# Table of all tokens and spread own rows by transfers, rank sums in four column tiles, an earlier load of rows, new orders

**Profiler page.** One profiled execution on the slowest core, in us unless ns is written; L12 is line 12 of the kernel. 1 busy time (PEld: TensorE's weight loads), 2 busy tenths in 40 slices (PEclk: granted clock), 3 DMA queues, 4 the chain that ended last, 5 costly groups with the idle time before them and its releaser, 6 DMA issues.

```text
span 111.0 us, 1935 instructions; the slowest of 8 cores (109.1 to 111.0 us)
## 1 busy us (share of the span) xinstructions
PE 98.8 (89%) x621; PEld 64.7 (58%) x621; DVE 72.9 (66%) x258; ACT 57.8 (52%) x137; POOL 34.0 (31%) x48
## 2 busy tenths in 40 slices
PE   0199398999999997999999999999998989899991
PEld 0145253436642753355449787787896757477990
DVE  3452867997589886498689465779585615855531
ACT  4231134972676247533978979800885255773220
POOL 6336499359973700000006423008300000000000
PEclk9999859999999999999999999999999999999999
DMA  2889999999600000000000000000000000000001
GB/s 58 172 214 272 286 287 358 333 305 236 239 19 0 0 0 0 0 9 0 0 0 0 0 6 3 0 0 3 0 0 0 6 0 0 0 6 0 0 0 47
DMA packets 3289, 7.94 MB, mean 72 GB/s; under 512 B 528, under 2 KB 1328, under 8 KB 3152
## 3 DMA queue, kind: packets, MB, share of 16 engines
q1 hardware_dynamic: 3280, 7.82, 24.6%
HBM read 7.69 MB, written 0.13 MB: 70 GB/s over the span
## 4 chain that ended last, share of the span: by engine, by line
PE 76%; DVE 10%; DMA 7%; issue 2%; SPq 2%; ACT 2%; DVEq 0%
PE bank L974 8%; DMA X<-in_x 7%; PE bank L774 5%; PE bank L844 5%; PE bank L957 5%; PE bank L1021 5%; PE bank L855 4%; PE bank L1048 4%; PE bank L778 4%; PE bank L868 4%; PE bank L755 3%; PE bank L879 3%; PE bank L799 3%; PE bank L749 3%; PE bank L806 3%; PE bank L991 2%
## 5 line engine op out<-in xcount | busy, mean ns | idle before, releaser
L1173 DVE TENSOR_REDUCE mx<-bank 128x16 f32<-128x512 f32 x18 | 12.0, 688 | 5.2 <-PE bank L778 5.1
L399 POOL TENSOR_SCALAR XN<-X,mv,rstd 128x128 f32<-128x128 f32 x16 | 12.7, 808 | 7.3 <-ACT rstd L544 4.2
L380 POOL TENSOR_SCALAR PX<-P 128x512 f32<-128x512 f32 x4 | 6.3, 1590 | 27.1 <-DVE P L1240 24.6
L974 PE MATMUL bank<-wdn,MID 128*128 128x256 f32 (+1 forms) x48 | 11.4, 382 | 0.0
L749 PE MATMUL bank<-W,XN 128*128 128x128 f32 x22 | 5.3, 333 | 5.5 <-DVE XN L399 5.5
L974 PEld LDWEIGHTS bank<-wdn,MID 128*128 128x128 f32 (+1 forms) x48 | 8.7, 190 | 1.1
L577 ACT ACTIVATE PT<-bank 128x512 f32<-128x512 f32 x16 | 8.4, 604 | 1.6 <-PE bank L806 1.6
L778 PE MATMUL bank<-W,shift 128*128 128x512 bf16 x18 | 7.5, 419 | 1.3 <-DVE shift L1165 1.3
L774 PE MATMUL bank<-KR,QR 128*128 128x512 f32 x16 | 8.5, 560 | 0.0
L749 PEld LDWEIGHTS bank<-W,XN 128*128 128x128 f32 x22 | 3.4, 164 | 7.7 <-DMA W<-in_w 5.0
L1255 DVE SCALAR_TENSOR_TENSOR beats<-PRW,P,W 128x256 bf16<-128x256 f32 x16 | 7.0, 498 | 1.0 <-ACT PRW L651 1.0
(11 more groups left out here) (191 smaller groups left out, 214.4 us busy)
## 6 DMA issues: line engine op xcount, KB each, us to landing
XBT<-in_x_t SPq DMA_DIRECT2D x4, 256.0 KB, 10.6
wdn<-in_w_down SPq DMA_DIRECT2D x1, 1024.0 KB, 16.2
W<-in_w SPq DMA_DIRECT2D x1, 848.0 KB, 12.1
X<-in_x SPq DMA_DIRECT2D x3, 256.0 KB, 8.7
wup<-in_w_up SPq DMA_DIRECT2D x1, 682.0 KB, 9.6
wdn<-in_w_dn SPq DMA_DIRECT2D x1, 576.0 KB, 18.0
wup<-in_w_up SPq DMA_DIRECT2D x1, 576.0 KB, 18.8
W<-in_w SPq DMA_DIRECT2D x1, 432.0 KB, 6.6
```

The source lines that it names most:

```text
L399: eng.tensor_scalar(out_rows, rows, mv[:, t, 0:1], rstd[:, t:t + 1], ALU.subtract, ALU.mult)\
L974: ins = pe.matmul(bank[k][:, 2 * D * (g % 2):2 * D * (g % 2) + 2 * D], MID[0:rows_in, NF * g + f, 128 * j:128 * j + 128], wdn[0:rows_in, f ...
L1173: dve.tensor_reduce(mx[:, at, :], bank[k][:].rearrange("p (h k) -> p h k", h=H), AX_X, ALU.max)\
```

**Timings so far.**

| | us |
|---|---|
| time, median of 3 runs | 112.01 (111.96 to 112.3) |
| the profiled execution's own time | 112.88 |
| its span, slowest core (all cores) | 111.0 (109.1 to 111.0) |
| busy TensorE | 98.8 |
| busy VectorE | 72.9 |
| busy ScalarE | 57.8 |
| busy GpSimd | 34.0 |

**Computes.**

```python
x = x + tanh(g_xattn[0]) * attention(layernorm(x), ctx, mask0)      # (4, 512, 128), 32 keys a batch, 16 heads
x = x + tanh(g_ffn[0]) * ffn0(layernorm(x))
x = x + tanh(g_xattn[1]) * attention1(ctx, layernorm(x), mask1)
x = x + tanh(g_ffn[1]) * ffn1(layernorm(x))                          # 16 routed experts, 4 a token, and 2 shared

def ffn0(x):                                                         # 8 experts, 2 share one W_up
    xf = x.reshape(2048, 128)
    Sm = softmax(xf @ Wr + br)                                       # (2048, 8)
    G_t, idx_t = top_k(Sm.T, 256)                                    # each expert takes the best 256 of ALL tokens
    tokens = xf[idx_t.T]
    mid = silu(einsum('keh,ehf->kef', tokens, W_up[group]) + b_up[group])
    out = einsum('kef,efh->keh', mid, W_down) + b_down
    return zeros_like(xf).at[idx].add(G[..., None] * out)
```

**Patch.** The probabilities of the first three batches are transposed by expert (PP: one transpose a batch, 32 rows of 128), copied by ScalarE, stored to a tensor in HBM, and read back with broadcast reads: PRW once (the own 256 tokens, all partitions, 1 MB) and a quarter of TAB for each of the three batches (256 KB each). Only the last batch's quarter is still made by transposes (TT:0:3). GpSimd no longer spreads the first three batches. The rank sums go to four 32-row column tiles after a product with zeros that opens the bank. The masking weights are split in two parts, and the rows of the second batch are loaded between them. On GpSimd a LayerNorm tile adds the negated mean and multiplies, and the first unit's tiles move there. All orders are written anew.

```diff
@@ -36,7 +36,7 @@
 NG_OWN = 128 // E0
 GT = OWN // NG_OWN
 
-P_SCALE, LEAST_P = 2.0 ** 64, 2.0 ** -66
+P_SCALE, LEAST_P, MOST_P = 2.0 ** 64, 2.0 ** -66, 2.0 ** 65
 
 BELOW_ONE = 1.0 - 2.0 ** -24
 
...
 BITS16 = ("mask_rows", "shift_rows", "ident16", "max_rows", "gate_rows", "expert", "same_expert", "band", "tie_break")
-W_PARTS = [W_COLS[_n][0] for _n in ("ident", "mask_rows", "wo0", "tie_break", "wk1")] + [NW]
-EARLY, MASKING, PROJECT, CHOICE, LAYER1 = range(5)
+W_PARTS = [W_COLS[_n][0] for _n in ("ident", "mask_rows", "shift_rows", "wo0", "tie_break", "wk1")] + [NW]
+EARLY, MASKING, VALUES, PROJECT, CHOICE, LAYER1 = range(6)
 
 S0, S1, S2, S3, TP, PQ, PV, SU = range(8)
...
@@ -84,39 +84,38 @@
 
 ORDER = {
     "tensor": """
-        LN:0:0 K:0:0 ID:4:4 Q:0:0 LN:0:1 V:0:0 SM:0:0 Q:0:1 SM:1:0 SM:2:0 LN:0:2 SM:3:0 Q:0:2 NT:0:0 S:0:0
-        SH:0:0 WR:0:0 SM:0:1 SM:1:1 SU:0:0 WR:1:0 SM:3:1 PV:0:0 SM:2:1 OX:0:0 LN:0:3 O:0:0 NT:0:1 S:0:1 LN:0:4
-        SH:0:1 Q:0:3 WQ:1:0 SU:0:1 SM:0:2 SM:1:2 PV:0:1 PR:0:0 SM:2:2 SM:3:2 OX:0:1 O:0:1 NT:0:2 S:0:2 SH:0:2
-        LN:1:0 PR:1:0 Q:0:4 SU:0:2 SM:0:3 SM:1:3 PV:0:2 SM:2:3 SM:3:3 OX:0:2 O:0:2 NT:0:3 S:0:3 SH:0:3 PR:2:0
-        SU:0:3 PV:0:3 PR:3:0 UP0:0:0 UP0:1:0 OX:0:3 O:0:3 UP0:2:0 UP0:3:0 RK:0:0 UP0:4:0 UP0:5:0 TT:0:0 DN:4:0
-        TT:0:1 DN:0:0 UP0:6:0 TT:0:2 UP0:7:0 UP0:8:0 TT:0:3 UP0:9:0 RT:0:0 UP0:10:0 UP0:11:0 DN:2:0 F1:0:0
-        DN:5:0 K:1:0 DN:6:0 DN:1:0 KW:1:0 F2:0:0 DN:3:0 DN:7:0 Z:0:0 Z:1:0 XT2:0:0 WR:2:0 LN:2:0 V:1:0 SM:4:0
-        XT2:0:1 ST:1:0 LN:2:1 RX:0:0 SM:4:1 NT:1:0 ST:1:1 NT:1:1 SH:1:0 WR:3:0 SH:1:1 SU:1:0 SU:1:1 PV:1:0
-        PV:1:1 RX:0:1 O:1:0 O:1:1 ID:0:12 LN:3:0 UP1:0:0 TG:0:0 LN:3:1 UP1:1:0 SG:0:0 SG:1:0 UP1:2:0 UP1:3:0
-        UP1:4:0 DN1:0:0 UP1:0:1 TG:0:1 SG:2:0 DN1:4:0 SG:3:0 UP1:1:1 UP1:2:1 SG:1:1 SG:0:1 DN1:2:0 UP1:3:1
-        DN1:0:1 DN1:1:0 DN1:3:0 UP1:4:1 SG:2:1 SG:3:1 DN1:1:1 DN1:4:1 DN1:2:1 DN1:3:1""",
+        ID:4:10 LN:0:0 K:0:0 Q:0:0 LN:0:1 SM:0:0 Q:0:1 SM:1:0 SM:2:0 WR:0:0 SM:3:0 LN:0:2 V:0:0 NT:0:0 Q:0:2
+        S:0:0 SH:0:0 LN:0:3 SM:0:1 SM:1:1 SU:0:0 PV:0:0 WR:1:0 SM:3:1 SM:2:1 OX:0:0 O:0:0 NT:0:1 S:0:1 SH:0:1
+        Q:0:3 LN:0:4 SU:0:1 SM:0:2 SM:1:2 PP:0:0 PV:0:1 SM:2:2 SM:3:2 OX:0:1 O:0:1 NT:0:2 S:0:2 SH:0:2 Q:0:4
+        SU:0:2 SM:0:3 SM:1:3 PV:0:2 LN:1:0 SM:3:3 SM:2:3 OX:0:2 O:0:2 NT:0:3 S:0:3 SH:0:3 WQ:1:0 SU:0:3 PV:0:3
+        OX:0:3 UP0:0:0 UP0:1:0 UP0:2:0 O:0:3 RK:0:0 DN:4:0 PP:0:1 PP:0:2 UP0:4:0 UP0:3:0 DN:0:0 RT:0:0 UP0:5:0
+        TT:0:3 UP0:6:0 UP0:7:0 DN:1:0 UP0:8:0 UP0:9:0 UP0:10:0 UP0:11:0 F1:0:0 DN:2:0 K:1:0 DN:6:0 DN:5:0 KW:1:0
+        F2:0:0 DN:3:0 DN:7:0 Z:0:0 Z:1:0 XT2:0:0 WR:2:0 LN:2:0 V:1:0 XT2:0:1 SM:4:0 LN:2:1 ST:1:0 NT:1:0 SM:4:1
+        SH:1:0 ST:1:1 NT:1:1 SU:1:0 SH:1:1 PV:1:0 WR:3:0 RX:0:0 SU:1:1 PV:1:1 RX:0:1 O:1:0 O:1:1 ID:0:12 LN:3:0
+        LN:3:1 UP1:0:0 TG:0:0 UP1:1:0 SG:0:0 SG:1:0 UP1:2:0 UP1:3:0 DN1:0:0 UP1:4:0 SG:3:0 DN1:1:0 DN1:4:0
+        SG:2:0 UP1:0:1 TG:0:1 UP1:1:1 DN1:3:0 SG:0:1 UP1:2:1 SG:1:1 DN1:2:0 SG:2:1 DN1:0:1 UP1:3:1 UP1:4:1
+        DN1:2:1 SG:3:1 DN1:1:1 DN1:4:1 DN1:3:1""",
     "scalar": """
-        RS:0:0 GT:0:0 XT:0:0 RS:0:1 QR:0:0 RS:0:2 QR:0:1 QT:0:1 XT:0:2 QR:0:2 NT:0:0 QT:0:2 EX:0:0 EX:1:0 EX:2:0
-        EX:3:0 RS:0:3 SU:0:0 RS:0:4 XT:0:3 NT:0:1 RS:1:0 EX:0:1 EX:1:1 EX:2:1 EX:3:1 RE:0:0 SU:0:1 QT:0:3 PR:0:0
-        NT:0:2 RS:1:1 EX:0:2 PR:1:0 EX:1:2 EX:2:2 EX:3:2 SU:0:2 QT:0:4 XT:1:0 NT:0:3 RS:1:2 EX:0:3 EX:1:3 EX:2:3
-        EX:3:3 PR:2:0 SU:0:3 PR:3:0 RE:1:2 UP0:0:0 UP0:1:0 UP0:2:0 UP0:3:0 RS:1:3 RK:0:0 TT:0:0 RE:3:3 UP0:4:0
-        UP0:5:0 TT:0:1 UP0:6:0 TT:0:2 UP0:7:0 UP0:8:0 UP0:9:0 TT:0:3 RT:0:0 UP0:10:0 UP0:11:0 KW:1:0 BD:0:0
-        BD:1:0 RS:2:0 XT2:0:0 XT:2:0 RS:2:1 XT2:0:1 XT:2:1 NT:1:0 NT:1:1 EX1:0:0 EX1:0:1 SU:1:0 SU:1:1 RS:3:0
-        RS:3:1 GA:0:0 GA:0:1 XT:3:0 UP1:0:0 UP1:1:0 GL:0:0 UP1:2:0 XT:3:1 UP1:4:0 UP1:3:0 UP1:0:1 UP1:1:1
-        UP1:3:1 UP1:2:1 UP1:4:1""",
+        RS:0:0 GT:0:0 XT:0:0 RS:0:1 XT:0:1 QT:0:0 QR:0:1 RS:0:2 QT:0:1 XT:0:2 RS:0:3 QR:0:2 EX:0:0 EX:1:0 EX:2:0
+        EX:3:0 QT:0:2 SU:0:0 XT:0:3 RS:0:4 NT:0:1 RS:1:0 EX:0:1 EX:1:1 EX:2:1 EX:3:1 RE:0:0 SU:0:1 PP:0:0 XT:0:4
+        NT:0:2 RS:1:1 EX:0:2 EX:1:2 EX:2:2 EX:3:2 QT:0:4 SU:0:2 XT:1:0 NT:0:3 RS:1:2 EX:0:3 EX:1:3 EX:2:3 EX:3:3
+        RE:1:2 SU:0:3 UP0:0:0 UP0:1:0 UP0:2:0 RS:1:3 RK:0:0 PP:0:1 RE:3:3 PP:0:2 UP0:3:0 UP0:4:0 UP0:5:0 UP0:6:0
+        TT:0:3 UP0:7:0 RT:0:0 UP0:8:0 UP0:9:0 UP0:10:0 UP0:11:0 KW:1:0 BD:0:0 BD:1:0 RS:2:0 XT2:0:0 RS:2:1
+        XT:2:0 XT2:0:1 XT:2:1 NT:1:0 EX1:0:0 NT:1:1 EX1:0:1 SU:1:0 SU:1:1 RS:3:0 RS:3:1 GA:0:0 GA:0:1 XT:3:0
+        UP1:0:0 UP1:1:0 UP1:2:0 UP1:3:0 XT:3:1 UP1:4:0 UP1:0:1 UP1:1:1 GL:0:0 UP1:2:1 UP1:3:1 UP1:4:1""",
     "vector": """
-        LS:0:0 LA:0:0 LS:0:1 SC:0:0 TH:0:0 K:0:0 LS:0:2 M0:0:0 QT:0:0 XT:0:1 M0:0:1 SM:0:0 SM:1:0 SM:2:0 SM:3:0
-        NM:0:0 V:0:0 LS:0:3 WR:0:0 SM:0:1 SM:1:1 LS:0:4 WR:1:0 SM:3:1 WG:0:0 SM:2:1 NM:0:1 LS:1:0 XT:0:4 R0:0:0
-        RM:0:0 QR:0:3 WQ:1:0 M0:0:2 RP:0:0 SM:0:2 SM:1:2 WG:0:1 SM:2:2 SM:3:2 NM:0:2 LS:1:1 M0:0:3 M1:0:0 R0:0:1
-        CM:0:0 QR:0:4 SM:0:3 SM:1:3 WG:0:2 SM:2:3 SM:3:3 NM:0:3 LS:1:2 CM:1:0 R0:0:2 RM:1:2 CM:2:0 WG:0:3 RP:1:2
-        CM:3:0 LS:1:3 R0:0:3 RM:3:3 RP:3:3 PK:0:0 CS:0:0 CS:0:1 CS:0:2 RL:0:0 CS:0:3 FL:0:0 PK:1:0 RL:1:0 CS:1:0
-        K:1:0 CS:1:1 CS:1:2 CS:1:3 FL:1:0 PG:0:0 G0:0:0 BD:0:0 BD:1:0 LS:2:0 XB:0:0 LA:2:0 WR:2:0 LS:2:1 XB:1:0
-        SM:4:0 LA:2:1 NM:1:0 V:1:0 SM:4:1 NM:1:1 WR:3:0 WG:1:0 WG:1:1 LS:3:0 LS:3:1 GM:0:1 GM:0:0 LA:3:0 GN:0:0
-        LA:3:1 GN:0:1 GA:0:0 TG:0:0 SG:0:0 GA:0:1 SG:1:0 TG:0:1 SG:3:0 SG:2:0 SG:0:1 SG:1:1 SG:2:1 FA:0:0 SG:3:1
+        LS:0:0 TH:0:0 SC:0:0 LS:0:1 M0:0:0 K:0:0 LA:0:1 QR:0:0 LS:0:2 SM:0:0 SM:1:0 SM:2:0 SM:3:0 WR:0:0 NM:0:0
+        LS:0:3 NT:0:0 M0:0:1 V:0:0 LS:0:4 SM:1:1 M1:0:0 SM:0:1 WR:1:0 WG:0:0 SM:3:1 SM:2:1 NM:0:1 LS:1:0 R0:0:0
+        RM:0:0 M0:0:2 QR:0:3 QT:0:3 RP:0:0 SM:0:2 PG:0:0 SM:1:2 WG:0:1 SM:2:2 SM:3:2 NM:0:2 LS:1:1 R0:0:1 M0:0:3
+        QR:0:4 CM:0:0 SM:1:3 SM:0:3 WG:0:2 SM:3:3 SM:2:3 NM:0:3 LS:1:2 CM:1:0 R0:0:2 RM:1:2 WQ:1:0 CM:2:0 WG:0:3
+        CM:3:0 LS:1:3 RP:1:2 R0:0:3 RM:3:3 RP:3:3 PK:0:0 CS:0:0 CS:0:1 CS:0:2 RL:0:0 CS:0:3 FL:0:0 PK:1:0 CS:1:0
+        CS:1:1 K:1:0 RL:1:0 CS:1:2 CS:1:3 FL:1:0 G0:0:0 BD:0:0 BD:1:0 LS:2:0 XB:0:0 LS:2:1 LA:2:0 XB:1:0 WR:2:0
+        LA:2:1 SM:4:0 NM:1:0 V:1:0 SM:4:1 NM:1:1 WR:3:0 WG:1:0 WG:1:1 LS:3:0 LS:3:1 GM:0:0 LA:3:0 GN:0:0 GM:0:1
+        LA:3:1 GN:0:1 GA:0:0 TG:0:0 SG:0:0 SG:1:0 GA:0:1 SG:3:0 SG:2:0 TG:0:1 SG:0:1 FA:0:0 SG:2:1 SG:1:1 SG:3:1
         FA:1:0""",
     "gpsimd": """
-        CM:0:0 C4:0:0 LA:0:1 KR:0:0 LA:0:2 WO:0:0 BO:0:0 KH:0:0 KR:0:1 XB:0:0 KR:0:3 LA:0:3 LA:0:4 XB:0:1 KR:0:2
-        XB:0:2 XB:0:3 PX:0:0 LA:1:0 PX:0:2 PX:0:1 PX:0:3 KH:1:0 WD:0:0 WO:1:0""",
+        LA:0:0 CM:0:0 BO:0:0 C4:0:0 KR:0:0 KR:0:3 LA:0:2 XB:0:0 KH:0:0 KR:0:1 LA:0:3 XB:0:1 WO:0:0 XB:0:2 KR:0:2
+        WO:1:0 LA:0:4 XB:0:3 LA:1:0 PX:0:3 WD:0:0 KH:1:0""",
 }
...
         LG, P0 = sb("LG", [128, NT, E0]), sb("P0", [128, NT, E0])
         lmax, lsm, lrc = sb("lmax", [128, NT]), sb("lsm", [128, NT]), sb("lrc", [128, NT])
-        PX, TAB = sb("PX", [128, B, TB, E0 * NG_OWN]), sb("TAB", [128, B * S])
+        PX, TAB = sb("PX", [128, TB, E0 * NG_OWN]), sb("TAB", [128, B * S])
+        P0T, p0_rows = sb("P0T", [TB * E0, B - 1, 128]), nc.dram_tensor("p0_rows", (B - 1, E0, S), F32).ap()
         PRW, beats = sb("PRW", [128, E0, OWN]), sb("beats", [128, E0, OT, OWN], BF16)
...
@@ -374,21 +375,24 @@
 
 
 
-        def sixteen_fold(eng, b):
-
-            eng.wait_ge(p0_done[group_of(b)], 1)
-            eng.tensor_scalar(PX[:, b].rearrange("p t (e g) -> p (t e) g", e=E0),
-                              spread(P0[:, TB * b:TB * b + TB, :].rearrange("p t e -> p (t e)"), 2, NG_OWN), LEAST_P,
-                              None, ALU.max).then_inc(px_done[b], 1)
+        def sixteen_fold(eng):
+
+            eng.wait_ge(p0_done[group_of(B - 1)], 1)
+            eng.tensor_scalar(PX[:].rearrange("p t (e g) -> p (t e) g", e=E0),
+                              spread(P0[:, TB * (B - 1):, :].rearrange("p t e -> p (t e)"), 2, NG_OWN), MOST_P,
+                              LEAST_P, ALU.min, ALU.max).then_inc(px_done, 1)
+
+        def near_rows(u):
+            b, j, n = UNITS[u]
+            return [(XN[:, near_tile(b, j + i), :], X[:, tile_of(u) + i, :]) for i in range(n)]
 
         def normalise(eng, a, b):
             eng.wait_ge(var_done, var_at[(a, b)] + 1)
             eng.wait_ge(rstd_done, rstd_at[(a, b)] + 1)
             if a == 0:
-                of, first, tiles = UNITS[b]
-                if of >= DEPTH:
-                    is_full(eng, TP, "LN", 0, ENDS[of - DEPTH])
-                pairs = [(XN[:, near_tile(of, first + j), :], X[:, tile_of(b) + j, :]) for j in range(tiles)]
+                if UNITS[b][0] >= DEPTH:
+                    is_full(eng, TP, "LN", 0, ENDS[UNITS[b][0] - DEPTH])
+                pairs = near_rows(b)
             elif a == 1:
```

(124 more changed lines are left out.)

**Outcome.**

| | kernel before | changed kernel |
|---|---|---|
| time, median (all runs of each) | 112.74 us, 10 runs (111.96 to 113.89) | 122.2 us, 10 runs (121.23 to 123.86) |
| spans of the eight cores | 109.1 to 111.0 us | 114.7 to 119.5 us |
| mean granted clock of the cores | 1.000, core 7: 0.985 | 0.928 to 0.956 |
| busy TensorE, VectorE | 98.8, 72.9 us | 101.6, 74.9 us |
| busy GpSimd | 34.0 us | 24.4 us |

A forecast was written before the change was run, and what follows sets the result against it. TensorE was taken to bound the kernel, with VectorE becoming the limit after 4.5 us of savings. 4.5 + 0.7 for the start - 2.3 for the memory trips = 2.9 us, giving 109.1 us, range 107.0 to 111.9 us.

The forecast's parts named there:

- TensorE's savings: On TensorE, spreading transposes, a copy wait and rank-sum time go, three transposes and a zero product come: 4.9 us less.
- The 1.0 us of slack for VectorE: VectorE's gates are ready 1.0 us before the first sum needing them; with this slack VectorE allows 4.5 us.
- The start: At the start, rows loaded ahead of half the masking weights and add-multiply normalising on GpSimd: 0.7 us gained.
- The read of the own rows: 1 MB read at 350 GB/s, landing 6 to 7 us after the copy; VectorE may stand 1 to 2 us.
- The table: Table quarters of the later batches, through memory, arrive late: about 1 us more of VectorE standing.
- the one named for the other side: Spread rows 5 us late, third batch's table 2 us late, VectorE blocks in order, TensorE waits: 113.5 us; slower: chance 0.12.

**Why the prediction was wrong.**

The forecast was 109.1 us, faster than before, and the time was 122.2 us against 112.74 us. The main cause is the trips of the router's probabilities through memory. With the own rows and the table made by transposes again, and all else of the change kept, the kernel took 114.35 us, 2.4 us over the kernel before in the same rounds (111.99 us), where the changed kernel was 9.5 us over it; so the trips cost 7.1 us more than the transposes that they replaced. About 4 us of this is the lower clock behind the waits for them. Step by step:

- TensorE's savings (4.9 us forecast). In size they were about right: the rank sums went from 1.75 to 0.55 us, and with the own rows read in four pieces, so that VectorE hardly waited for them, the stretch that lost three of the four groups of own-row transposes was 2.2 us shorter than with transposes in the same orders (20.06 against 22.24 us). The column tiles brought nothing to the time: alone in the kernel before they gave 112.68 us against 111.99 us, a ratio of 1.0041 whose interval holds 1. The stretch from the last batch's output to the gated sum was 18.65 us with and without them, because VectorE's pick of the ranks starts right behind its own probabilities of the last batch, and TensorE then stood 0.90 us for VectorE.
- The 1.0 us of slack for VectorE between its gates (78.56 us) and the first gated sum (79.54 us). This step failed: the six products of TensorE in between (1.42 us) come behind a product that waits for VectorE's last flags. In the trace of the kernel before these flags are ready at 77.66 us and TensorE takes them at 78.03 us, so the slack was 0.4 us.
- The start (0.7 us forecast). It came to 0.8 us at the first batch's output, but by another way, so the hit is luck. The first maxima started 2.3 us earlier (10.96 against 13.30 us, medians over the cores), with a LayerNorm tile on GpSimd at 491 instead of 808 ns, and 1.6 us were given back before the first output. From 9 to 18 us TensorE had a mean clock of 0.63 on the page's core and 0.72 to 0.87 on the others, where seven cores of the kernel before had 1.00 and one 0.81. The fall is not the whole reason: from the first maxima to the first output the kernel before took 13.3 to 13.9 us at full clock, the changed one 15.0 to 16.7 us, and the two cores of its variants with transposes that kept full clock there still took 14.6 and 15.1 us. The rest stays open. TensorE also had ten products of zeros at the very start and had stood 1.7 us at about 7 us, before the fall; which of the two brought it was not tried.
- The read of the own rows. This is the step that failed most. The forecast took 1 MB at the 350 GB/s of the weight loads, 3.0 us, and 6 to 7 us from copy to landing, with VectorE standing 1 to 2 us. The store took 2.03 us and the read 10.01 us; VectorE stood 4.42 us on the page's core and 3.2 to 5.3 us on all. From 41 to 47 us the core moved 175 GB/s with the engines 94% busy, so a rate seen on loads of weights was carried to a broadcast read of one 8 KB source in pieces of 1 KB, where it does not hold; which of its features makes it slow was not tried. With no other read beside it, it still took 9.4 to 10.3 us. With the same megabyte in four reads and each comparison waiting for its own quarter, the kernel was 4.1 us over the kernel before, 5.4 us less. The Trainium skill, in "DMA: Bandwidth & Descriptors", section "Measured (HBM→SBUF, 128 partitions, SWDGE, issued from GpSimd)", gives 6.15 us of transfer time for a 1 MB load from a queue of another engine, with one core running. The trace does not agree for this read on eight cores; its 10.0 us decide.
- The table (1 us forecast for late tables). VectorE waited 3.88 and 2.99 us. The batches went one behind the other on one queue: store, read, and the next store of 16 KB, which was issued behind that read and took 3.83 us, landing 0.2 us after it, then its read of 3.46 us. With the table by transposes again the kernel was 5.8 us over the kernel before, 3.7 us less, and the stretch went from 24.84 to 21.04 us.
- The clock, of which the forecast said nothing. Behind each of the two waits the granted clock fell to the lower level (1.2 GHz). TensorE stood 3.4 us before the first fall and 4.8 us before the second on the page's core. The second fall came on all eight cores. The first did not: on cores 5 and 3, whose TensorE stood 2.1 and 2.9 us there, the clock stayed up, and they ended at 114.7 and 115.6 us; on the six others it fell (TensorE stood 2.6 us on core 7 and 3.4 to 4.3 us on the rest, so the length of that wait alone does not decide it), and they ended at 117.8 us or later. The effect was shown by keeping TensorE on products of zeros while it waited: VectorE waited for the transfers as long as before (4.4 us and 6.7 us against 4.4 and 6.6 us, medians over the cores), the clock stayed up, and the excess over the kernel before fell from 9.5 to 5.6 us. The Trainium skill, in "TensorE: Matmul & The Clock Gate", section "HAM oscillation — how this bites in real kernels", describes products that begin cold after every wait for a DMA; this trace agrees behind the second wait, with 2.90 us for six products that took 1.53 us when the wait was filled, and on six of eight cores behind the first.
- The new orders. The forecast gave them no price. With both transfers undone, 2.4 us were left over the kernel before. The stretch between the last output and the gated sum had grown by as much (21.05 against 18.65 us), and the other stretches together were 0.6 us shorter. The trace shows VectorE waiting 2.48 us for the sums of the first flags, which TensorE forms behind expert products that the new order places ahead; before, this wait was 0.39 us. That the orders are the cause is read from the traces and not isolated by a run.

The sum of the stretches: own rows 25.66 - 20.06 = 5.6 us, table 24.84 - 21.04 = 3.8 us, new order 21.05 - 18.65 = 2.4 us, less the gains of 0.78, 0.84, 1.50 and 0.10 us, is 8.6 us, by which the works moved. The loss by the clock (about 4 us) is inside the first two terms. Of the forecast's mechanisms the one named for the other side, spread rows 5 us late and table 2 us late with engines blocked in order, is what happened; its price of 113.5 us was far too low, since it had one table wait of 2 us where there were two, of 3.88 and 2.99 us, and nothing for the clock.

**What to carry to other kernels.**

Work of 0.4 to 0.7 us each on a busy engine is not replaced for nothing by a store and a read: count the whole trip (here 12 us for 1 MB, about 10 us from the copy of one table quarter to the landing of the next) against the moment at which an engine that works in order reaches the wait, and price the read by a transfer of the same kind, not by the best slice of the page. Where such a read must be, cut it so that each consumer waits for its own piece; here this alone brought back 5.4 of 9.5 us. And price a wait on TensorE twice, once for itself and once for the products behind it at the lower clock. Before a saving on one engine is booked, ask whether the next engine's chain passes through the same work: a gap between its result and the next step is not slack if that gap is filled by products that waited for it.
